# Two layers of attention and feed-forward: layer 1's keys turned once, the other parity fetched by DMA

**Profiler page.** One profiled execution on the slowest core, in us unless ns is written; L12 is line 12 of the kernel. 1 busy time (PEld: TensorE's weight loads), 2 busy tenths in 40 slices (PEclk: granted clock), 3 DMA queues, 4 the chain that ended last, 5 costly groups with the idle time before them and its releaser, 6 DMA issues.

```text
span 98.9 us, 2394 instructions; the slowest of 8 cores (96.3 to 98.9 us)
## 1 busy us (share of the span) xinstructions
PE 91.5 (93%) x820; PEld 76.0 (77%) x820; DVE 66.3 (67%) x221; ACT 63.9 (65%) x200; POOL 56.5 (57%) x63
## 2 busy tenths in 40 slices
PE   5969969799999999999997999999989999999990
PEld 5939949677677978868976787898778898758890
DVE  0453298878988647967693999998799192633241
ACT  5053877999999995422451978968698478865000
POOL 0200399596849958999830499996754609600000
PEclk9999999999999999999999999999999999999999
DMA  2699899999000000000333489999971430000001
GB/s 60 137 292 226 230 283 234 206 251 272 7 0 0 7 0 0 0 0 7 128 112 99 86 153 317 274 341 288 288 256 35 108 85 0 7 0 0 0 0 53
DMA packets 13531, 11.96 MB, mean 121 GB/s; under 512 B 1104, under 2 KB 10448, under 8 KB 13520
## 3 DMA queue, kind: packets, MB, share of 16 engines
q1 hardware_dynamic: 13520, 11.82, 44.5%
HBM read 10.64 MB, written 1.18 MB: 120 GB/s over the span
## 4 chain that ended last, share of the span: by engine, by line
PE 78%; ACT 7%; DVE 5%; DMA 5%; issue 2%; SPq 0%
PE ps_T L494 13%; PE ps_O L521 8%; PE ps_S L480 7%; PE ps_O L511 7%; PE ps_S L275 6%; PE ps_S L475 5%; DMA w_raw<-in_w_dram 5%; PE ps_M L275 4%; PE ps_T L275 4%; ACT prob L1058 4%; PE ps_O L275 3%; PE ps_S L355 2%; DVE w_split L741 2%; PE ps_T L438 2%; PE ps_S L419 2%
## 5 line engine op out<-in xcount | busy, mean ns | idle before, releaser
L1195 POOL TENSOR_TENSOR prob<-prob,rinv 128x512 f32<-128x512 f32 (+1 forms) x32 | 29.2, 933 | 14.4 <-DVE rinv L838 14.2
L1058 ACT ACTIVATE prob<-ps_S,nmax 128x256 f32<-128x256 f32 (+1 forms) x64 | 28.4, 479 | 6.0 <-DVE nmax L833 4.8
L1186 POOL TENSOR_TENSOR w_split<-w_raw,w_split 128x512 fp32r<-128x512 f32 (+1 forms) x11 | 12.1, 1124 | 9.0 <-ACT w_split L1027 9.0
L494 PE MATMUL ps_T<-ident,prob 128*128 128x128 f32 x112 | 15.4, 277 | 0.0
L1058 ACT ACTIVATION_READ_ACCUMULATOR prob<-ps_S,nmax 128x1 f32 x64 | 15.3, 239 | 0.0
L494 PEld LDWEIGHTS ps_T<-ident,prob 128*128 128x128 f32 x112 | 12.4, 141 | 2.4 <-issue 1.3
L1066 ACT ACTIVATE probT<-ps_T 128x512 f32<-128x512 f32 x18 | 10.7, 616 | 3.0 <-PE ps_T L494 2.9
L833 DVE TENSOR_REDUCE nmax<-ps_S 128x2 f32<-128x512 f32 x16 | 10.4, 680 | 1.5 <-PE ps_S L480 1.5
L831 DVE CUSTOM_DVE_ANT_0 ps_S<-ps_S,mask 128x128 f32<-128x128 f32 (+1 forms) x32 | 10.5, 384 | 1.1 <-PE ps_S L475 0.9
L1027 ACT ACTIVATE w_split<-w_raw 128x512 fp32r<-128x512 f32 x12 | 7.6, 675 | 3.8 <-DMA w_raw<-in_w_dram 3.8
L521 PE MATMUL ps_O<-probT,v 128*64 128x128 f32 x128 | 8.8, 278 | 0.4 <-ACT oT L1070 0.4
(11 more groups left out here) (174 smaller groups left out, 171.7 us busy)
## 6 DMA issues: line engine op xcount, KB each, us to landing
w_raw<-in_w_dram SPq DMA_DIRECT2D x12, 256.0 KB, 5.0
we<-in_We_dram SPq DMA_DIRECT2D x1, 2048.0 KB, 12.3
we<-in_We_dram SPq DMA_DIRECT2D x8, 256.0 KB, 7.5
v_scratch<-w_raw SPq DMA_DIRECT2D x2, 512.0 KB, 4.1
v<-v_scratch SPq DMA_DIRECT2D x16, 64.0 KB, 2.6
w_out<-in_lin_dram SPq DMA_DIRECT2D x1, 512.0 KB, 7.7
w_out<-in_wo_dram SPq DMA_DIRECT2D x1, 512.0 KB, 9.3
cos_k<-in_cos_k_dram SPq DMA_DIRECT2D x1, 256.0 KB, 5.5
```

The lines of the kernel that those rows point to most:

```text
L494: last = pe.transpose(o[:, n * P:(n + 1) * P], src[:, n * P:(n + 1) * P], ident[:, :])
L1058: ins = act.activation(p[:, a * keys:(a + 1) * keys], o[:, a * keys:(a + 1) * keys], ACT.Exp, bias=nm[:, a:a + 1], scale=-1.0 if u < N0 el ...
L1186: ins = pool.tensor_tensor(w_split[layer][:, 1, piece, cols], w_raw[:, piece, cols], w_split[layer][:, 0, piece, cols].bitcast(F32), ALU.s ...
L1195: pool.tensor_tensor(pv, pv, rinv[:, k % NP_, :].unsqueeze(2).broadcast_to([P, 2, keys]), ALU.mult).then_inc(norm_ready, 1)
```

**Old kernel.**

| what | before |
|---|---|
| time, median of 2 runs | 100.24 us (99.69 to 100.79) |
| time of the profiled execution | 100.65 us |
| span of its slowest core (all: 96.3 to 98.9) | 98.9 us |
| TensorE matmul busy | 91.5 us (93%) |
| VectorE, ScalarE, GpSimd busy | 66.3, 63.9, 56.5 us |
| chain that ended last, by engine | PE 78%, ACT 7%, DVE 5%, DMA 5% |
| granted TensorE clock of the slowest core | 1.000 |

**Task.**

```python
xn = _layernorm(x)                                   # x: (8, 256, 128)
x = x + _L0_attn_ref(xn, ...) + _L0_ffn_ref(xn, ...)  # causal attention, ternary linear
xn = _layernorm(x)
x = x + _L1_attn_ref(xn, wq, wk, wv, wo) + _L1_ffn_ref(xn, Wg, W1, W2)  # top-1 of 8 experts

def _L1_attn_ref(x, wq, wk, wv, wo):                 # B, N = 8, 256; 16 heads of 64
    q, k, v = x @ wq.T, x @ wk.T, x @ wv.T           # (B, 256, 1024)
    q, k, v = [a.reshape(B, 16, N, 64) for a in (q, k, v)]   # no transpose
    q, k = apply_rope(q), apply_rope(k)
    w = softmax(einsum('bhnd,bhmd->bhnm', q, k) / 8)
    out = einsum('bhnm,bhmd->bhnd', w, v)
    return out.reshape(B, N, 1024) @ wo.T
```

**Patch.** k has two slots, is rotated by one addition and turned once (`kT`). From PSUM it goes into half 0 of a tile's k1; two DMAs for each tile copy partitions 0 to 63 of it onto 64 to 127 of half 1, and the other way round (`swap_halves`). The keys of a head now lie in the order token, chunk pair, so that v's gather is one transfer for each tile. The first scores of a tile wait for its swap. The lists of all engines are put in a new order; of TensorE's, the part from the first layer 1 projection to the scores of tile 1 is shown whole, as it is after.

```diff
-        k_tok = sb("k_tok", [P, NT, NJ, 3, DK])
+        k_tok = sb("k_tok", [P, NT, H, DK])
...
-        k1 = sb("k1", [P, NT, HPT, 2, NJ, TPH])
+        k1 = sb("k1", [P, NT, 2, HPT, TPH, NJ])
...
-            dst = q1[:, t, :, 4 * f:4 * f + 4, :] if name == "qT" else k1[:, t, :, int(name == "kO"), 4 * f:4 * f + 4, :]
+            dst = q1[:, t, :, 4 * f:4 * f + 4, :] if name == "qT" else (
+                k1[:, t, 0, :, :, 4 * f:4 * f + 4].rearrange("p h t a -> p h a t"))
...
-                for j in range(NJ):
-                    sp.dma_start(v1[j * TPH:(j + 1) * TPH, t * HPT:(t + 1) * HPT, :],
-                                 rows[:, j * P:(j + 1) * P].rearrange("(h t) c -> t h c", t=TPH)).then_inc(v_moved[t], 16)
-
+                sp.dma_start(v1[:, t * HPT:(t + 1) * HPT, :],
+                             rows.rearrange("(h t) (j c) -> (t j) h c", t=TPH, c=P)).then_inc(v_moved[t], 16)
+
+            def swap_halves(t):
+
+                sp.wait_ge(emptied["kT", t], 1)
+                sp.wait_ge(emptied["kT", t + 2], 1)
+                for s in range(2):
+                    half, other = slice(s * DK, (s + 1) * DK), slice((1 - s) * DK, (2 - s) * DK)
+                    sp.dma_start(k1[half, t, 1, :, :, :], k1[other, t, 0, :, :, :]).then_inc(k_swapped[t], 16)
+
+            swap_halves(0)
             move_v(0)
...
             for e in range(E):
                 sp.dma_start(we2[:, e, :, :], t_in["We2"][e].rearrange("(f p) d -> p f d", p=P)).then_inc(we2_loaded, 16)
+            swap_halves(1)
             move_v(1)
...
-                        after("kO", tile_of(u) + 2 * f)
+                    pe.wait_ge(k_swapped[tile_of(u)], 32)
...
-                            last = pe.matmul(o[:, a * T:(a + 1) * T], q1[rows, t, n, :, :].rearrange("p j t -> p (j t)"),
-                                             k1[rows, t, n, :, :, :].rearrange("p e j t -> p (e j t)"), start=True, stop=True)
+                            last = pe.matmul(o[:, a * T:(a + 1) * T].rearrange("p (e c) -> p e c", e=2),
+                                             q1[rows, t, n, :, :].rearrange("p j t -> p (j t)"),
+                                             k1[rows, t, :, n, :, :].rearrange("p e t j -> p e (t j)"), start=True, stop=True)
...
-                        pe.wait_ge(v_moved[tile_of(u)], 16 * NJ)
+                        pe.wait_ge(v_moved[tile_of(u)], 16)
...
-                if name == "k":
-                    pool.tensor_tensor(k_tok[:, t, 4 * f:4 * f + 4, 0, :], c[:, :, 1, :], s[:, :, 1, :], ALU.add).then_inc(rotated, 1)
```

More of the change, by code:

```diff
@@ L68 @@
 ROTATED = [t for t in ORDER if t[0] in ("k", "q")]
-OUT1 = ["S0", "M"]
+OUT1 = ["S0", "S1"]
 def bank_of(name, m):
@@ L77, in engines_of @@
     return TASKS[name, m][1]
-def rotations(name, m):
-    return sum(1 + (n == "k") for n, _ in ROTATED[:ROTATED.index((name, m))]) + 1
 def tile_of(u):
@@ L180, in build @@
         we1_loaded, we2_loaded, out_stored = sem("we1_loaded"), sem("we2_loaded"), sem("out_stored")
-        v_left, v_moved = [[sem(f"{n}{t}") for t in range(NT)] for n in ("v_left", "v_moved")]
+        v_left, v_moved, k_swapped = [[sem(f"{n}{t}") for t in range(NT)] for n in ("v_left", "v_moved", "k_swapped")]
         v_dram = nc.dram_tensor("v_scratch", (T, HD), F32, kind="Internal").ap()
@@ L351, in turn @@
                 o, t, f = banks[bank_of(name, m)], m % 2, m // 2
-                pe.wait_ge(rotated, rotations(name[0], m) + (name == "kO"))
+                pe.wait_ge(rotated, ROTATED.index((name[0], m)) + 1)
                 for j in range(4 * f, 4 * f + 4):
-                    pair = {"qT": q_tok[:, t, 2 * j:2 * j + 2, :], "kT": k_tok[:, t, j, 1:3, :], "kO": k_tok[:, t, j, 0:2, :]}[name]
+                    pair = (q_tok if name == "qT" else k_tok)[:, t, 2 * j:2 * j + 2, :]
                     last = pe.transpose(o[:, (j - 4 * f) * P:(j - 4 * f + 1) * P], pair.rearrange("p b d -> p (b d)"), ident[:, :])
@@ L538, in _ @@
             project_qk0("Q", 0)
+            project_qk0("K", 0)
+            project_qk0("Q", 1)
+            project_qk0("K", 1)
             after("xT", 0)
-            project_qk0("K", 0)
-            project_qk0("K", 1)
-            project_qk0("Q", 1)
+            after("Q", 0)
             scores(0)
-            after("Q", 0)
-            scores(1)
-            after("K", 1)
             project("V", 0)
             after("K", 0)
+            scores(1)
+            after("Q", 1)
             project_qk0("K", 2)
+            project_qk0("Q", 3)
@@ L550, in _ @@
+            after_exps(0)
             project_qk0("Q", 2)
-            after("Q", 1)
-            project_qk0("Q", 3)
-            after_exps(2)
+            after("K", 1)
             project_qk0("K", 3)
[L555 to L561, removed]
             after("K", 2)
             threshold()
-            scores(4)
-            turn_probs(1)
-            after("V", 1)
@@ L567, in _ @@
[L567 to L579, removed]
+            after("V", 0)
+            turn_probs(0)
+            after("Q", 2)
+            scores(2)
+            scores(3)
+            after("threshold", 0)
+            project("V", 1)
@@ L580, in _ @@
+            turn_probs(1)
+            after("K", 3)
+            outputs(0)
+            scores(4)
+            after("Q", 3)
+            project("V", 2)
+            scores(5)
+            turn_probs(2)
+            outputs(1)
+            scores(6)
+            turn_probs(3)
+            outputs(2)
+            scores(7)
+            outputs(3)
+            after("V", 2)
+            turn_probs(4)
+            after("V", 1)
+            out_first(0)
             outputs(4)
-            after("V", 2)
@@ L582, in _ @@
-            out_first(0)
             out_last(0)
             turn_probs(5)
-            after_exps(14)
+            after_outputs(4)
             project("V", 3)
-            outputs(5)
-            after_exps(15)
+            after("out", 0)
             transpose_x(1)
             turn_probs(6)
-            after_exps(13)
[L592 to L596, removed]
-            after_copies(7)
-            project("q", 0)
@@ L599, in _ @@
[L599 to L608, removed]
+            after_exps(14)
+            project("k", 0)
+            after("xT", 1)
+            project("k", 2)
+            after_exps(12)
+            project("v", 0)
+            turn_probs(7)
+            after_exps(15)
@@ new lines, in _ @@
+            project("q", 0)
+            after("v", 0)
+            project("q", 2)
+            after("V", 3)
+            turn("kT", 0)
+            after("k", 2)
+            turn("kT", 2)
+            after("kT", 0)
+            outputs(5)
+            after("kT", 2)
+            project("v", 2)
+            outputs(6)
+            after("q", 2)
+            turn("qT", 0)
+            after_exps(13)
+            turn("qT", 2)
+            outputs(7)
+            after("qT", 0)
+            after("qT", 2)
@@ L609, in _ @@
+            scores(8)
+            after("k", 0)
+            after("q", 0)
+            scores(9)
+            after_copies(7)
             out_first(1)
             out_last(1)
[L611 to L618, removed]
-            after("out", 1)
-            turn("qT", 2)
-            after("kT", 2)
-            transpose_x(2)
@@ L623, in _ @@
[L623 to L628, removed]
+            scores(10)
+            scores(11)
+            after("v", 2)
+            transpose_x(2)
+            after("out", 1)
+            turn_probs(8)
+            after_outputs(7)
             project("k", 1)
-            project("v", 1)
             after("xT", 2)
             project("k", 3)
-            after("kT", 0)
-            logits()
@@ L635, in _ @@
-            scores(10)
-            scores(11)
+            after_exps(20)
+            project("q", 1)
+            turn_probs(9)
             after("k", 1)
[L638 to L641, removed]
+            outputs(8)
+            after_exps(21)
+            project("v", 3)
             after("k", 3)
             project("q", 3)
[L644 to L654, removed]
+            after_exps(23)
             turn("kT", 1)
             after_exps(22)
-            project("v", 3)
-            after("kO", 1)
+            logits()
+            turn_probs(10)
+            after("logit", 0)
+            turn("kT", 3)
+            after("q", 1)
+            project("v", 1)
+            after("q", 3)
@@ L659, in _ @@
             turn("qT", 1)
             outputs(9)
-            after("kT", 1)
[L662 to L667, removed]
-            scores(13)
[L669 to L673, removed]
+            after_copies(10)
+            turn("qT", 3)
+            outputs(10)
+            after("v", 1)
@@ L674, in _ @@
+            place()
+            after("qT", 3)
+            turn_probs(11)
+            after("place", 0)
+            after("v", 3)
+            scores(12)
+            after("kT", 3)
+            after("kT", 1)
+            scores(13)
```

(272 more changed lines are left out.)

**Estimate beforehand.** The prediction took the chain of waits, from the first layer 1 projections to the last output projection, to be almost all TensorE. It summed 100.24 - 1.76 + 0.5 - 0.4 = 98.6 us, range 96.6 to 101.6 us.

**Effect.** New time over old: 1.0505, so slower.

The change makes the kernel slower. The time went to 107.46 us (median of 13 runs, 104.93 to 113.61) against 100.96 us for the kernel before (median of 10 runs); the ratio is 1.0505, with a 95% interval of 1.0411 to 1.06. In some executions the cores of one die run at a lower clock and the time is longer: the ratios leave out these and others well above a kernel's fastest (three of the 13 are left here), so that this one is lower than 107.46 / 100.96, and as cores 6 and 7 did so from about 13 us on in the profiled execution (110.53 us), what follows is read on cores 0 to 5.

A forecast was written before the change was run, and what follows sets the result against it.

The forecast's parts named there:

- The four turns saved: On TensorE's chain, four turns of k with chunks exchanged, four transposes each, go: 4 x 0.44 = 1.76 us less.
- A credit of 0.4 us for waits that the new order closes: On the chain of waits, the new order of the lists was to close some waits, taking 0.4 us off.
- A swap costs about 3 us on quiet queues and hides for tile 0: Before tile 0's scores, the swap, priced like v's store (2.7 us), hides behind a projection, q turns and three output groups.
- A wait of 0.5 us for the swap of tile 1: Before tile 1's scores, reached at about 72 us, the swap lands at 72 to 73 us; 0.5 us charged.
- The strongest way to slower: Tile 1's swap, issued at 70 us, delays scores to 75.5 us, outputs 2 us more: about 104 us; slower, chance 0.18.

**Why the prediction was wrong.**

The forecast was 98.6 us; it came out at 107.46 us, outside the range, and slower. The main cause is the DMA that brings tile 1's keys to the other half of the partitions (the swap): issued behind 4 MB of expert weights, it arrives 1.9 to 4.9 us after TensorE is ready for it (cores 0 to 5), and on four of these six TensorE then runs at its lower clock for a stretch. With this DMA and tile 1's v issued halfway through the second 2 MB of the weights, and nothing else changed, the ratio to the kernel before went from 1.0505 to 0.9989.

- **The four turns saved, 1.76 us: in line with the runs.** With the swaps left out, the changed kernel took 99.54 us, a ratio of 0.9817, or 1.7 us to the good beside runs of the kernel before at 101.26 us. This is the sum of the saved turns, the new order, the slower copies and the single gather of v; they were not run apart.
- **A credit of 0.4 us for waits that the new order closes: near the mark by luck.** Waits of TensorE of 0.8, 0.4 and 0.2 us did go (core 0, without swaps), but two of about 0.6 us came. One of them is for ScalarE's copy of k, which takes 1.13 us in the new layout; both were gone when it wrote runs of 16 numbers in 0.59 us. The prediction did not weigh that the copies that remain become slower; the net was 0.2 us.
- **A swap costs about 3 us on quiet queues and hides for tile 0: too low.** The price was that of a store of v, 2.7 us. With the weights out of its way, the swap took 0.5 us of issue and then 4.4 us to land on core 0, and TensorE waited 0.7 and 1.3 us there for the two swaps. Bytes were a poor measure of it; the nearest row had another source and another target. These two waits are about what the saved turns bring in, and the kernel with the swap between the weights ties with the kernel before.
- **A wait of 0.5 us for the swap of tile 1: the step that failed.** It stood on the swap landing at 72 to 73 us and TensorE arriving at 72 us. The swap let the scores begin only at 73.0 to 77.4 us on cores 0 to 5, and TensorE, ready at 70.2 to 70.6 us on cores 0, 1 and 4 and at 71.9 to 72.5 us on the other three, waited 1.9 to 4.9 us. The weights did start sooner, at 49.97 instead of 54.30 us on core 0, more than the 2 us assumed, and the swap was issued there at 66.76 us; but its scores began 6.9 us later. The prediction left 4 to 5 us for this, from an issue at about 67.8 us; its own price for a transfer behind the weights would have given 67.8 + 5.5 = 73.3 us. It counted when SyncE could issue; it had to count when the bytes ahead had landed. Two runs show that. With the swap put between the two halves of the last 2 MB of weights, it was issued on core 0 at the same time, but the DMA engines moved 20 GB/s just before instead of 294 GB/s, and it landed in 4.37 us instead of 6.11. When ScalarE's copies were made 0.5 us shorter each, the swap was issued 1.34 us sooner on core 4 and its scores began only 0.38 us sooner.
- **The clock was not in the sum.** Behind the waits of cores 0, 1, 2 and 5 the granted clock fell (on core 0 to 0.75 and 0.82 on average in two stretches of 4 us, between its levels of 1.2 and 2.4 GHz): the next scores took 3.46 us on core 0 against 2.00 us on core 3, and by the start of the scores after them core 0 had lost 1.63 us. On core 0 the whole difference is these two: with the swap between the weights its scores began 73.63 - 71.87 = 1.76 us earlier, and 1.76 + 1.63 = 3.39 us, where the spans differ by 101.5 - 98.2 = 3.3 us. Matmuls of ones in the wait kept the scores at 2.00 us on all cores, so it is the standing still that lowers the clock. The Trainium skill says the same ("TensorE: Matmul & The Clock Gate", section "What's actually happening"): the clock gate follows how busy the engine has been, with 1.2 GHz for an idle engine and 2.4 GHz for a busy one; the traces here agree, in the scores of 3.46 and 2.00 us.
- **The strongest way to slower named the right mechanism, not its full size.** It had the swap land 5.5 us after its issue and delay the scores by 3.5 us, and then the outputs wait 2 us for v, for 104 us. The scores' wait was 1.9 to 4.9 us; the wait for v did not come, the clock did, and the slowest core sets the time: of cores 0 to 5 of the profiled execution, core 2, whose swap SyncE could issue only at 69.77 us, had a span of 105.0 us where core 4 had 99.3 us. The prediction gave it a chance of 0.18, although the store of v had already taken 5.5 us behind the weights in the kernel before, against 2.7 us on quiet queues.

**What to carry to other kernels.**

A DMA on the critical path should not be issued behind a large prefetch: work out when the bytes ahead of it have landed, not only when the issuing engine is free, and split the prefetch so that the small transfer goes between its parts. Here the ratio to the kernel before was 1.0505 with the small transfer behind all of the prefetch and 0.9989 with it between the parts; going ahead of all of it made the prefetch late instead (1.0612). A wait of some microseconds on TensorE can cost more than its length: behind waits of 2.8 to 4.9 us the next matmuls took 2.99 to 3.65 us in place of 2.00 us at a lower clock, and behind waits of 1.9 and 2.6 us they did not. Work saved ahead of a wait can merely lengthen it: with the shorter copies of k, TensorE's wait grew from 2.56 to 3.51 us on core 4.

**What the runs showed of the hardware.**

- ScalarE copies 512 numbers per partition from PSUM in 0.59 us when it writes runs of 16 numbers, and in 1.11 to 1.18 us when it writes single numbers 32 bytes apart. The Trainium skill ("SBUF — State Buffer", section "Door 1: The DMA port swizzle") says that accesses which go to a new 16-byte line each time pay a penalty; a step of 32 bytes does that, and the copies agree.
- A swap of 512 KB between the halves of the partitions, in two DMAs, landed 4.4 us after the issue of its first DMA had ended when it went between the weights, and after 6.1 us behind all of them (core 0 in both). Its place in the queue was worth 1.7 us to the DMA and about 5 us to the kernel (ratios of 0.9989 and 1.0505).
- Issuing eight transfers of 256 KB behind one of 2 MB held SyncE for 14.9 to 15.9 us (cores 0 to 5), so that on core 2 the next DMA was issued only at 69.77 us.
